# Norms that add the negated mean and then multiply with rstd, and a new order of every engine's program

## The edit

The norms no longer make `nmr`. The four tiles are computed as `(x + (-mean)) * rstd`, one small instruction less in each of the 32 norms, and `nmean` gets a second buffer. The programs of all engines and of the queue are ordered anew, both before the steps and in them; no other operation is added or removed. The border between the part before the steps and the steps moves too, so that some shifts in the diff only rotate the cycle. On GpSimd the cycle of a step is only rotated. On ScalarE, `exp` now stands ahead of the rounding of the second norm (`round_x(b + 1, 1)`), and the rounding of the first norm (`round_x(b + 7, 0)`) and `round_e` stand ahead of the squares.

```diff
-        nmean = sb("nmean", [P, T])
+        nmean = [sb(f"nmean{n}", [P, T]) for n in range(2)]
-        nmr = [sb(f"nmr{n}", [P, T]) for n in range(2)]
...
 # queue of transfers: before the steps
+            load_w(wq_sb, Wq, "wq")
             load_w(wk_sb, Wk, "wk")
-            load_w(wq_sb, Wq, "wq")
             load_x(0)
             load_ctx()
-            load_b1()
             load_x(1)
-            load_mask()
...
             def step(b):
                 load_x(b + 8)
+                turn_lo(b + 5, 0)
                 turn_hi(b + 1, 1)
                 turn_lo(b + 1, 1)
-                turn_lo(b + 5, 0)
+                turn_hi(b + 6, 0)
                 store(b - 2)
                 turn_e(b + 3)
-                turn_hi(b + 7, 0)
...
 # GpSimd
-                steps = (4, 3)[n]
-                pool.wait_ge(norm_steps[n], val(b, steps, steps - 2))
+                steps = (3, 2)[n]
+                pool.wait_ge(norm_steps[n], val(b, steps, steps - 1))
                 nc.gpsimd.tensor_tensor(rstd[n][:, :], vare[n][:, :], mhalf[:, :], ALU.pow) \
-                    .then_inc(norm_steps[n], 1)
-                pool.wait_ge(norm_steps[n], val(b, steps, steps - 1))
-                nc.gpsimd.tensor_tensor(nmr[n][:, :], less_mean[:, :], rstd[n][:, :], ALU.mult) \
                     .then_inc(norm_steps[n], 1)
...
                 for j in range(T):
                     last = nc.gpsimd.tensor_scalar(xh[n][b % 2][:, j, :], src[:, j, :],
-                                                   rstd[n][:, j:j + 1], nmr[n][:, j:j + 1],
-                                                   ALU.mult, ALU.add)
+                                                   less_mean[:, j:j + 1], rstd[n][:, j:j + 1],
+                                                   ALU.add, ALU.mult)
...
             norm(2, 0)
+            norm(3, 0)
             shift(0)
-            norm(3, 0)
             norm(4, 0)
             shift(1)
             norm(5, 0)
             shift(2)
+            shift(3)
+            norm(0, 1)
 
             def step(b):
-                add_b2(b - 1)
-                norm(b, 1)
-                shift(b + 3)
                 norm(b + 6, 0)
                 add_residual(b - 2)
+                add_b2(b)
+                norm(b + 1, 1)
+                shift(b + 4)
...
 # ScalarE
             def step(b):
-                gelu(b - 1, 5)
-                round_h(b - 1, 2)
-                gelu(b - 1, 6)
-                gelu(b - 1, 7)
-                round_h(b - 1, 3)
-                round_e(b + 2)
-                squares(b + 1)
-                round_x(b + 6, 0)
                 gelu(b, 0)
                 gelu(b, 1)
                 round_h(b, 0)
                 gelu(b, 2)
                 gelu(b, 3)
                 round_h(b, 1)
+                exp(b + 4)
                 round_x(b + 1, 1)
-                exp(b + 4)
                 gelu(b, 4)
+                gelu(b, 5)
+                round_e(b + 3)
+                round_h(b, 2)
+                gelu(b, 6)
+                gelu(b, 7)
+                round_x(b + 7, 0)
+                round_h(b, 3)
+                squares(b + 2)
...
 # VectorE
             def step(b):
-                lo(b - 1, 2)
+                scores(b + 4)
+                mask_scores(b + 4)
                 split_x(b + 5, 0)
-                lo(b - 1, 3)
-                split_e(b + 2)
-                raw_statistics(b + 7)
-                scores(b + 4)
-                statistics(b + 7)
-                mask_scores(b + 4)
+                row_max(b + 4)
                 invert_sums(b + 2)
-                row_max(b + 4)
                 lo(b, 0)
                 residual(b + 2, 0)
                 lo(b, 1)
                 split_x(b + 1, 1)
                 scale_z(b - 1)
                 residual(b + 2, 1)
+                split_e(b + 3)
+                lo(b, 2)
                 means(b + 2)
                 sum_e(b + 3)
+                raw_statistics(b + 8)
+                lo(b, 3)
+                statistics(b + 8)
...
 # TensorE
             def step(b):
-                second_product(b - 1, 0)
-                second_product(b - 1, 1)
-                first_product(b, 0)
-                first_product(b, 1)
-                score(b + 4)
+                attend(b + 2, 0)
                 first_product(b, 2)
                 first_product(b, 3)
                 second_product(b - 1, 2)
-                attend(b + 2, 0)
                 second_product(b - 1, 3)
                 first_product(b, 4)
                 first_product(b, 5)
                 attend(b + 2, 1)
                 first_product(b, 6)
                 first_product(b, 7)
+                second_product(b, 0)
+                second_product(b, 1)
+                first_product(b + 1, 0)
+                first_product(b + 1, 1)
+                score(b + 5)
```

More of the change, by code:

```diff
@@ L388, in load_mask @@
                   .then_inc(loaded["mask"], 16)
+            load_w(wq_sb, Wq, "wq")
             load_w(wk_sb, Wk, "wk")
-            load_w(wq_sb, Wq, "wq")
             load_x(0)
             load_ctx()
-            load_b1()
             load_x(1)
-            load_mask()
             load_w(wv_sb[:, :, :], Wv, "wv")
             load_w(wo_sb[:, :, :], Wo, "wo")
+            load_b1()
             load_x(2)
+            load_b2()
+            load_x(3)
+            load_x(5)
+            load_x(4)
             load_w(w1_sb[:, :, :], w1, "w1")
-            load_x(3)
-            load_x(4)
+            turn_hi(1, 0)
             load_w(w2_sb[:, :, :], w2, "w2")
-            load_x(5)
-            turn_hi(1, 0)
+            load_x(6)
             turn_lo(1, 0)
+            load_mask()
             turn_hi(2, 0)
-            turn_lo(2, 0)
-            load_x(6)
-            turn_lo(3, 0)
             turn_sign_2(0)
             turn_hi(3, 0)
-            load_b2()
-            turn_e(1)
+            turn_lo(2, 0)
+            turn_lo(3, 0)
             turn_sign_1(0)
             turn_hi(4, 0)
-            turn_sign_2(1)
[L418 to L423, removed]
+            turn_e(1)
+            load_x(7)
+            turn_sign_1(1)
+            turn_lo(4, 0)
+            turn_hi(5, 0)
+            turn_e(2)
+            turn_sign_2(1)
             def step(b):
                 load_x(b + 8)
+                turn_lo(b + 5, 0)
                 turn_hi(b + 1, 1)
                 turn_lo(b + 1, 1)
-                turn_lo(b + 5, 0)
+                turn_hi(b + 6, 0)
                 store(b - 2)
                 turn_e(b + 3)
-                turn_hi(b + 7, 0)
             for b in range(B + 2):
@@ L467, in norm @@
                         .then_inc(norm_steps[0], 1)
-                    nc.gpsimd.tensor_scalar(nmean[:, :], st[b % 2][:, :, 0], -1.0, 1.0, ALU.mult,
+                    nc.gpsimd.tensor_scalar(nmean[b % 2][:, :], st[b % 2][:, :, 0], -1.0, 1.0, ALU.mult,
                                             ALU.mult).then_inc(norm_steps[0], 1)
-                    less_mean = nmean
+                    less_mean = nmean[b % 2]
                 else:
@@ L696, in _ @@
             copy_wvT()
-            round_x(0, 0)
+            round_x(1, 0)
             copy_values(0)
-            round_x(1, 0)
             copy_values(1)
             copy_M(0)
+            round_x(0, 0)
             copy_c(0)
+            copy_c(1)
             copy_M(1)
-            copy_c(1)
             round_x(2, 0)
-            sign_2(0)
             copy_V(0)
             row_sums_1()
+            sign_2(0)
+            round_x(3, 0)
             copy_M(2)
@@ L711, in _ @@
             round_e(0)
-            row_sums_2()
-            round_x(3, 0)
             copy_V(1)
@@ L717, in _ @@
             sign_1(0)
+            round_x(4, 0)
             copy_V(2)
-            round_x(4, 0)
+            sign_1(1)
+            row_sums_2()
+            copy_V(3)
             exp(1)
-            sign_1(1)
+            sign_2(1)
             round_e(1)
-            copy_V(3)
+            round_x(5, 0)
             squares(0)
-            sign_2(1)
-            round_x(5, 0)
+            exp(3)
             copy_V(4)
@@ L729, in _ @@
             copy_V(6)
+            round_e(2)
             copy_V(7)
             round_x(0, 1)
-            exp(3)
+            squares(1)
+            round_x(6, 0)
             def step(b):
-                gelu(b - 1, 5)
-                round_h(b - 1, 2)
-                gelu(b - 1, 6)
-                gelu(b - 1, 7)
-                round_h(b - 1, 3)
-                round_e(b + 2)
-                squares(b + 1)
-                round_x(b + 6, 0)
                 gelu(b, 0)
@@ L1084, in largest_mags @@
                                         ALU.mult).then_inc(mags_diag_ready, 1)
+            head_selector()
             copy_wT(0)
@@ L1088, in _ @@
             raw_statistics(0)
-            head_selector()
             statistics(0)
             bias_bounds()
+            copy_kq_heads()
             copy_ctxT(0)
```

(116 more changed lines are left out.)

## The program it belongs to

```python
def _layernorm(x, axis=-1, eps=1e-05):
    m = jnp.mean(x, axis=axis, keepdims=True)
    v = jnp.var(x, axis=axis, keepdims=True)
    return (x - m) / jnp.sqrt(v + eps)

# cross-attention (query = layernorm(x), key = value = ctx)
scores = qh @ kh.T / sqrt(HD); scores = where(mask, -1e9, scores)
out = tile(softmax(scores) @ vh, H) @ Wo
# feed-forward (input = layernorm(x)); bw = mean(|w|, axis=1) * sign(w)
h = gelu(x @ bw1.T + b1, approximate=False)
out = h @ bw2.T + b2

x = x + xattn(layernorm(x), ctx, ctx, mask)      # x: (16, 512, 256)
x = x + ffn(layernorm(x))                        # w1: (1024, 256), w2: (256, 1024)
```

## The kernel as it stood

| | |
|---|---|
| median of 3 executions | 330.69 us (329.61 to 330.78) |
| profiled execution, span from the first to the last instruction | 326.1 us |
| TensorE busy (matmuls) | 301.0 us, 92% |
| ScalarE busy | 270.1 us, 83% |
| VectorE busy | 265.9 us, 82% |
| GpSimd busy | 234.9 us, 72% |
| mean granted TensorE clock | 0.937 |

### Profiler output for the unedited kernel

The page is one execution under the profiler, slowest core; times in us unless marked ns, Lnnn a source line. Parts: engine busy times, 40 slices in busy tenths (PEclk is TensorE's granted clock), DMA queues, the critical chain, the costliest instruction groups (busy, mean ns, idle before and its releaser), DMA issues.

```text
span 326.1 us, 6210 instructions
## 1 busy us (share of the span) xinstructions
PE 301.0 (92%) x2055; PEld 204.9 (63%) x2055; DVE 265.9 (82%) x589; ACT 270.1 (83%) x444; POOL 234.9 (72%) x396
## 2 busy tenths in 40 slices
PE   5899789749999999999999999999999999999994
PEld 4635557425777676667666766676677666667773
DVE  3699997888899997999799979987896759657353
ACT  1048867398999989998999999999999999898760
POOL 2480795867698999999989998995748556584431
PEclk9996555787999999999999999999999999999999
DMA  7795527945563768466736572546061505233211
GB/s 230 245 384 120 128 49 148 194 113 97 63 148 54 173 110 219 58 165 125 202 59 159 141 194 51 94 118 161 16 144 36 131 16 131 46 103 80 115 65 64
DMA packets 85184, 40.34 MB, mean 124 GB/s; under 512 B 77464, under 2 KB 80672, under 8 KB 85152
## 3 DMA queue, kind: packets, MB, share of 16 engines
q1 hardware_dynamic: 84240, 39.90, 50.7%
q10 hardware_dynamic: 912, 0.05, 0.2%
HBM read 12.80 MB, written 8.39 MB: 65 GB/s over the span
## 4 chain that ended last, share of the span: by engine, by line
PE 46%; POOL 18%; ACT 16%; DVE 9%; issue 5%; DMA 3%; SPq 0%; ACTq 0%; POOLq 0%; DVEq 0%
PE psZ L1416 18%; PE psY L1401 18%; POOL xh L490 7%; ACT psY L625 5%; POOL x1b L514 3%; PE psY L1302 3%; ACT magnitudes L606 3%; POOL rstd L479 3%; ACT h_hi L634 3%; POOL w_sb L525 3%; DMA ctx_sb<-in_ctx 2%; PE psW L1357 2%; PE psW L1377 2%; ACT L625 2%; DVE st_raw L766 2%
## 5 line engine op out<-in xcount | busy, mean ns | idle before, releaser
L1416 PE MATMUL psZ<-sgn2T,h_hi 128*128 128x256 f16 x512 | 114.2, 273 | 0.4
L1416 PE MATMUL psZ<-sgn2T,h_lo 128*128 128x256 f16 x512 | 114.2, 273 | 0.0
L899 DVE SCALAR_TENSOR_TENSOR h_lo<-psY,h_scale,h_hi 128x1024 f16<-128x1024 f32 x64 | 81.7, 1279 | 35.1 <-ACT h_hi L634 34.8
L1401 PE MATMUL psY<-xT_hi,sgn1T 128*128 128x512 f16 x256 | 98.0, 383 | 7.2 <-DVE h_lo L899 6.1
L1401 PE MATMUL psY<-xT_lo,sgn1T 128*128 128x512 f16 x256 | 98.0, 383 | 0.0
L625 ACT ACTIVATE psY<-psY,b_col,alpha1x 128x512 f32<-128x512 f32 x128 | 91.3, 745 | 6.6 <-PE psY L1401 5.6
L634 ACT ACTIVATE h_hi<-psY,h_scale 128x1024 f16<-128x1024 f32 x64 | 71.3, 1114 | 5.7
L525 POOL TENSOR_TENSOR w_sb<-w_sb,x1b 128x256 f32<-128x256 f32 x62 | 43.1, 729 | 38.1 <-DVE w_sb L913 38.1
L1416 PEld LDWEIGHTS psZ<-sgn2T,h_hi 128*128 128x128 f16 x512 | 50.1, 98 | 10.7 <-issue 2.1
L1416 PEld LDWEIGHTS psZ<-sgn2T,h_lo 128*128 128x128 f16 x512 | 50.1, 98 | 8.6
L514 POOL TENSOR_TENSOR x1b<-x,b_bc 128x256 f32<-128x256 f32 x64 | 54.0, 874 | 2.0
(11 more groups left out here) (160 smaller groups left out, 434.1 us busy)
## 6 DMA issues: line engine op xcount, KB each, us to landing
out_x<-w_sb SPq DMA_DIRECT2D x15, 512.0 KB, 3.0
x_in<-in_x SPq DMA_DIRECT2D x4, 512.0 KB, 4.2
ctx_sb<-in_x SPq DMA_DIRECT2D x4, 512.0 KB, 4.4
w_sb<-in_L_ffn_w SPq DMA_DIRECT2D x2, 1024.0 KB, 8.1
wkq<-in_x SPq DMA_DIRECT2D x4, 512.0 KB, 6.2
ctx_sb<-in_ctx SPq DMA_DIRECT2D x1, 1024.0 KB, 7.7
wvv<-in_x SPq DMA_DIRECT2D x2, 512.0 KB, 4.6
vh_tile<-in_x SPq DMA_DIRECT2D x2, 512.0 KB, 4.7
```

The costliest lines, as they stand in the source:

```text
L899: nc.vector.scalar_tensor_tensor(out=h_lo[q][:, :, :], in0=psY[q % 2][:, :, :], scalar=h_scale[:, :], in1=h_hi[q][:, :, :], op0=ALU.mult, ...
L1401: last = nc.tensor.matmul(psY[q % 2][:, c % 2, :], sgn1T[:, c, k, :], part[b % 2][:, :, k, :], start=(n == 0), stop=(n == 2 * KD - 1))
L1416: last = nc.tensor.matmul(Z[n][:, (j % 2) * D:(j % 2 + 1) * D].rearrange("p (k t) -> p k t", k=KD), part[q][:, u, j * P:(j + 1) * P], sgn2 ...
```

## A guess before measuring

The prediction took a ScalarE-GpSimd loop as the limit: 0.9 us saved, about 2 added, net 1.1 over some 3.5 turns, 3 to 4 us slower. With the start at 0 and 1 us off for slack: 333.0 us, between 326.0 and 338.0.

## Measured

Faster: a run takes 2.6% less time than it did.

The changed kernel takes 320.9 us in the median of four executions, the kernel before 330.15. The ratio is 0.974, with a 95% interval of 0.969 to 0.979: 2.6% faster, outside the predicted range and on the other side.

The account below looks back on a forecast made before the run.

Parts of the forecast that it names:

- The loop between ScalarE and GpSimd: Between about 90 and 208 us: claimed to set the pace, 32.7 us for two sequences, 11.3 ScalarE and 21.4 GpSimd.
- the term for the two roundings of a norm: ScalarE, between exponentials and squares: two roundings of about 1 us each newly in the loop, about 2 us more.
- the prediction's sum: Loop loses 0.9 us, gains about 2, net 1.1 longer; some 3.5 turns make 3 to 4 us slower.
- The saving of the formula: GpSimd's norms without nmr and its wait: 0.3 us saved a norm, three norms in the loop, 0.9 us.
- A term that the sum put at nothing: GpSimd's residual sum in the loop: no change of its time was counted.
- The start: First 60 us, reordered with no work saved but three small norms' steps: counted as 0, error of several us.
- behind the last norms of the first kind: Behind 208 us: TensorE sets the pace and nothing changes.
- the strongest to the other side: Loop not the limit; GpSimd's tiles avoid VectorE's, shorter start, TensorE without gaps: about 326.5 us; faster at 0.32.

## Afterwards

### Why the prediction was wrong

**The main cause.** The new formula of the norms and the new order of the steps gain together what neither gains alone. With formula and steps both new and the old order ahead of the steps, the kernel took 0.981 of the time before (0.975 to 0.988). The formula alone gave 0.9995, the new steps alone 0.997. From the product of sequence 2 with the second feed-forward weight to that of sequence 10 the kernel before took 130.5 us, the formula alone 130.0, the new steps alone 131.0, both 125.7, where TensorE's own pace makes 125.3. The chain of work that ended last shows how: between 106 and 206 us it was 55 us GpSimd and 35 ScalarE before. With the formula alone it was 51 us ScalarE and 21 GpSimd, with the new steps alone 46 VectorE and 39 ScalarE, and with both TensorE, 94 us. Either change alone only hands the pace to another chain. The prediction added the parts up as if each counted by itself.

**The loop between ScalarE and GpSimd** was read as the limit of the steps: exponentials to squares on ScalarE, then norm, shift, norm, residual, sum, norm and shift on GpSimd, 32.7 us for two sequences against 31.3 of TensorE's steps. For the kernel before this holds, as the chain was that loop. With both changes a turn of it takes 31.8 and 31.4 us, and TensorE has no wait left. That it was the only limit is not so: with the formula alone the chain left GpSimd for the greater part, and the time did not change.

**The step that failed most** is the term for the two roundings of a norm that the new order puts between the exponentials and the squares, "about 2 us more". The instructions do stand there, but ScalarE's part of the loop, from the shift's end at 117.45 us to the end of the squares at 129.05, measures 11.6 us, and 11.2 in the two turns behind it, against 11.3 before and 13.3 by the prediction. What was overlooked is the load of the table for the exponentials, 1.28 us, which stands right ahead of them in ScalarE's program and needs nothing from GpSimd. Before, it stood behind a rounding that had to wait for the norm. Now the exponentials come first, the load runs while GpSimd still shifts, and they start 0.6 us behind the shift in place of 1.9. To exchange these two calls in the kernel that had the formula alone took the stretch named above from 130.0 to 128.3 us, and the whole to 0.992 (0.988 to 0.996), or to 0.995 by the medians of all ten executions: a gain where the prediction's sum had a loss. The Trainium skill (page "ScalarE: Activation LUTs", section "What ACT_TABLE_LOAD costs") puts a load at about 1283 ns, which the rows show, and adds a drain of some 1380 ns for a switch; here the exponentials started at 118.07 us, right as the load of 116.78 ended, so the drain does not show.

**The saving of the formula** was put at 0.3 us a norm, 0.9 in the loop. GpSimd's part of the loop went from 21.4 us to 20.2 (129.05 to the next shift but one, which ends at 149.21), 1.2 us, but most of that is not the formula's. Its three norms gave 0.4 to 0.7 us in two turns, as the tiles of one of them ran longer (2.6 and 2.7 us in place of 2.2).

**A term that the sum put at nothing** is GpSimd's residual sum with the second bias (`x1b`). It takes 2.8 us in place of 3.8, as in the new order it no longer runs beside VectorE's splitting of a norm. That gives the loop 1.0 us; what exceeds the 1.2 is taken back by waits and the other residual sum, which got longer. This is the order's: with the new steps and the old formula the sum took 2.8 us too, with the formula alone 3.8 to 4.0.

**Why the new steps alone gain nothing** the prediction did not ask. With the new steps and the old formula the small product `nmr` meets VectorE's splitting of a norm and takes up to 1.29 us in place of 0.20, and VectorE's small `x_nmean` meets GpSimd's residual sums and takes 1.5 to 2.0 us. The latter stands in the chain that ended last, the former does not. In the changed kernel `x_nmean` takes 0.16 to 0.43 us. That leaving out `nmr` moves it out of the way is what the runs suggest; the way from one to the other is not shown.

**The start**, what each engine does ahead of the steps, was counted as 0 with an error of several us. It gave 5.0 us of the 8.8 in the profiled executions. What goes with it is TensorE's granted clock from 40 to 50 us, 0.84 in the changed kernel and 0.50 before. Two kernels with the same program up to the steps got 0.84 and 0.50 there, took 2.01 and 3.78 us for the same eight small matmuls, and reached the first product with the second weight at 74.2 and 79.9 us. With the new start alone the kernel measured 0.996 (0.989 to 1.002): the order ahead of the steps is not by itself worth 5 us, it is worth that when the clock is granted, and that part of the gain is luck as far as the runs show. Of the three kernels with the new start, three of four, two of four and one of ten executions were 4 to 7 us below the others of the same kernel, at a higher mean clock. Whether the order makes it likelier was not settled. Set against each other, 0.974 with the new start and 0.981 without have intervals that overlap.

**What held**: behind the last norms of the first kind TensorE sets the pace and nothing changes (84.9 us before and 85.5 after, from sequence 10 on). The way that the prediction named as the strongest to the other side, GpSimd's tiles that no longer meet VectorE's, a shorter start and a TensorE without gaps, is the one that came; its time, 326.5 us, still undersized it.

**What stays open**: of the 4.3 us that the new steps give once the formula is new (130.0 to 125.7), the exchange on ScalarE accounts for 1.8. Which of the other shifts gives the rest was not tried; GpSimd's shorter residual sum, and earlier rounding and splitting of the exponentials, for which TensorE had waited, are only candidates.

### What to carry to other kernels

When several engines are nearly always busy (91 to 97% here), a change that shortens one of them should be costed with the others held at their own limits. Here the formula alone took GpSimd's share of the chain from 55 us in 100 to 21, and ScalarE's rose from 35 to 51; two changes that are worth nothing apart were worth 1.9% together. When calls change places on ScalarE, place the table loads as well: a load can run during a wait if it stands ahead of the waiting activation, and not if a call that waits stands in front of it. A tiny instruction on GpSimd or VectorE can cost as much as what it meets on the other (0.20 us became 1.28, 0.18 became 2.01), so look at what runs beside it in the new order before you take its median.

### What the runs showed of the hardware

A GpSimd product of 128x4 elements lasted 0.20 us undisturbed and 1.28 us beside a VectorE instruction on 128x1024 elements of 1.22 us. The reverse holds as well: a VectorE instruction on 128x4 elements, 0.18 us elsewhere, lasted 2.01 us until four GpSimd sums were over. And one and the same program was granted TensorE's full clock for part of 40 to 50 us in one execution and stayed at the 1.2 GHz level in another, with 5.6 us between them at the first product with the second weight, 0.9 of which were there at 42 us.
